# A decoder layer's cross-attention: heads of odd and even units share one output projection, row maxima one group to a slot

## The diff under test

The values get one more column of ones at the left. For even units the weighing takes a head's 16 dimensions and the ones behind them, as before, and leaves them in rows 0 to 16 of a quarter. For odd units it takes 32 columns, which leaves the dimensions in rows 16 to 31 and the sums in row 15. VectorE then merges an odd unit into the upper rows of the even one, with a predicated copy; the sums likewise. Logarithm, reciprocal, normalisation and the output projection run on two merged pairs in place of four units. Of the row maxima, one group goes to each of slots 8 to 11 and 0 to 6, where two slots had two groups and the first came in slot 9. The split of the context in two parts moves from slots 1 and 4 to slot 7, and ScalarE's copy of the maxima (mT) from slot 8 to slot 7.

```diff
+    upper = np.repeat((row[:, None] % 32 >= DK).astype(np.int32), 2 * S, axis=1)
...
+def dims_of(v):
+    return v[:, 1:NH * VW + 1].rearrange("p (h d) -> p h d", h=NH)[:, :, 0:DK]
+def weighed(v, h):
+    first, last = (h * VW + 1, (h + 1) * VW + 1) if h // 4 % 2 == 0 else ((h + 1) * VW - 2 * DK, (h + 1) * VW)
+    return v[:, first:last]
...
-    MAXIMA = {9: (2, (0,)), 10: (2, (1, 2)), 11: (2, (3,)), 0: (1, (4,)), 1: (1, (5,)), 2: (1, (6,)), 3: (1, (7,)), 4: (1, (8,)), 5: (1, (9, 10))}
+    MAXIMA = {**{8 + g: (2, (g,)) for g in range(4)}, **{g - 4: (1, (g,)) for g in range(4, GROUPS_OF)}}
...
                 for i in range(4):
-                    mm = pe.matmul(pv_bank[32 * i:32 * i + VW, u * S:(u + 1) * S], V[k][:, j, c, u * 4 + i, :], PT[...],
+                    v = weighed(V[k][:, j, c, :], u * 4 + i)
+                    mm = pe.matmul(pv_bank[32 * i:32 * i + v.shape[1], u * S:(u + 1) * S], v, PT[...],
...
-                                for u in range(UNITS):
-                                    mm = pe.matmul(misc[0:S, 0:E], aN[:, u * S:(u + 1) * S], wo[:, u, :], start=(u == 0), stop=(u == UNITS - 1))
+                                for w in range(2):
+                                    mm = pe.matmul(misc[0:S, 0:E], aN[:, w, :], wo[:, w, :], start=(w == 0), stop=(w == 1))
...
-                        if slot == 1 and there(b + 4, B):
+                        if slot == 7 and there(b + 4, B):
                             high(dve, ctxp[j][0][:, :], ctxr[:, :]).then_inc(s["ctx_high"], 1)
-                        if slot == 4 and there(b + 4, B):
                             dve.wait_ge(s["ctx_high"], b + 5)
                             dve.tensor_tensor(ctxp[j][1][:, :], ctxr[:, :], ctxp[j][0][:, :], ALU.subtract).then_inc(s["ctx_low"], 1)
...
-                            dve.stream_shuffle(zb[:, :], aT[:, :], [DK] * 32).then_inc(s["zb_done"], 1)
+                            for r in range(2):
+                                dve.stream_shuffle(zb[r][:, :, :], by_unit[:, :, r, :], [DK - r] * 32).then_inc(s["zb_done"], 1)
+                            dve.wait_ge(s["zb_done"], b * 4 - 2)
+                            dve.copy_predicated(zb[0][:, :, :], upper[:, :, :], zb[1][:, :, :]).then_inc(s["zb_done"], 1)
+                        if there(b - 1, B) and slot == 4:
+                            dve.copy_predicated(by_unit[:, :, 0, :], upper[:, :, :], by_unit[:, :, 1, :]).then_inc(s["zb_done"], 1)
...
-                            dve.tensor_tensor(aN[:, :], aT[:, :], rz[:, :], ALU.mult).then_inc(s["aN_done"], 1)
+                            dve.wait_ge(s["zb_done"], b * 4)
+                            dve.tensor_tensor(aN[:, :, :], by_unit[:, :, 0, :], rz[:, :, :], ALU.mult).then_inc(s["aN_done"], 1)
...
-                        if there(b + 1, B) and slot == 8:
+                        if there(b + 1, B) and slot == 7:
                             act.activation(mT[:, :], mx_bank[0][0:NH, 0:S // 2].bitcast(BF16), ACT.Copy).then_inc(s["mT_sb"], 1)
```

More of the change, by code:

```diff
@@ L68, in constants @@
     own_batch = (batch_of[:, None] == np.arange(FT)[None, :] // S).astype(f)
+    upper = np.repeat((row[:, None] % 32 >= DK).astype(np.int32), 2 * S, axis=1)
     own_rows = np.repeat((row[:, None] % LR == np.arange(LR)[None, :]).astype(f)[:, :, None], E // LR, axis=2)
-    return {"c_own_batch": own_batch, "c_own_rows": own_rows, "c_vmask": vmask, "c_ident": ident, "c_masks": np.ascontiguousarray(masks), "c_keep": keep.reshape(128, SEG * S)}
+    return {"c_upper": upper.reshape(128, 2, S), "c_own_batch": own_batch, "c_own_rows": own_rows, "c_vmask": vmask, "c_ident": ident, "c_masks": np.ascontiguousarray(masks), "c_keep": keep.reshape(128, SEG * S)}
 def after(eng, sem, value):
@@ L172, in shared_tiles @@
         + [(f"xp{k}{i}", [128, KE, GT], F32R) for k in range(2) for i in range(2)],
-        [("KS00", [SHIFT_ROW + 1, NH, SC], BF16), ("QS00", [SHIFT_ROW + 1, NH, S], BF16), ("V0", [128, 2, CHUNKS, NH, VW], F32)])
+        [("KS00", [SHIFT_ROW + 1, NH, SC], BF16), ("QS00", [SHIFT_ROW + 1, NH, S], BF16), ("V0", [128, 2, CHUNKS, NH * VW + 1], F32)])
     m.gla = {**g1, **g2}
@@ L297, in values @@
         act.wait_ge(s["v_ps"], i + 1)
-        act.activation(t["V0"][:, 0, i, :, 0:DK], out[:, 0:E].rearrange("p (h d) -> p h d", h=NH), ACT.Identity, scale=t["vmask"][:, i:i + 1]).then_inc(s["v_sb"], 1)
+        act.activation(dims_of(t["V0"][:, 0, i, :]), out[:, 0:E].rearrange("p (h d) -> p h d", h=NH), ACT.Identity, scale=t["vmask"][:, i:i + 1]).then_inc(s["v_sb"], 1)
     if g == 15:
@@ L795, in attention_phase @@
     ctxp = [[m.att[f"ctxp{j}{i}"] for i in range(2)] for j in range(2)]
-    wo = sb("wo", [128, UNITS, E])
+    wo = sb("wo", [128, UNITS // 2, E])
+    upper = sb("upper", [128, 2, S], I32)
     idb = sb("idb", [128, 128], BF16)
@@ L799, in attention_phase @@
     QS = [[sb(f"QS{k}{j}", [SHIFT_ROW + 1, NH, S], BF16) if k or j else m.att["QS00"] for j in range(2)] for k in range(2)]
-    V = [m.att["V0"], sb("V1", [128, 2, CHUNKS, NH, VW])]
+    V = [m.att["V0"], sb("V1", [128, 2, CHUNKS, NH * VW + 1])]
     RING = 6
@@ L809, in attention_phase @@
     aT = sb("aT", [128, W])
[L810 to L813, removed]
+    zb = [sb(f"zb{i}", [128, 2, S]) for i in range(2)]
+    lz = sb("lz", [128, 2, S])
+    rz = sb("rz", [128, 2, S])
+    aN = sb("aN", [128, 2, S])
+    by_unit = aT[:, :].rearrange("p (w r s) -> p w r s", w=2, r=2)
     r2 = sb("r2", [S, E])
@@ L830, in attention_phase @@
     N = PAIRS
-    NW = 7 * 16
+    NW = 8 * 16
     def pieces(p, j):
@@ L864, in _ @@
             sp.dma_start(wo[:, :, :], io["Wo_units"]).then_inc(s["w_here"], 16)
+            sp.dma_start(upper[:, :, :], io["c_upper"]).then_inc(s["w_here"], 16)
             sp.wait_ge(s["ones_done"], 2)
@@ L970, in weigh @@
                 for i in range(4):
-                    mm = pe.matmul(pv_bank[32 * i:32 * i + VW, u * S:(u + 1) * S], V[k][:, j, c, u * 4 + i, :], PT[(j * SLOTS + slot) % RING][:, i * S:(i + 1) * S],
+                    v = weighed(V[k][:, j, c, :], u * 4 + i)
+                    mm = pe.matmul(pv_bank[32 * i:32 * i + v.shape[1], u * S:(u + 1) * S], v, PT[(j * SLOTS + slot) % RING][:, i * S:(i + 1) * S],
                                    start=(c == 0), stop=(c == CHUNKS - 1), skip_group_check=True)
@@ L1054, in _ @@
                     for c in range(CHUNKS):
-                        dve.tensor_copy(V[k][:, j, c, :, DK:DK + 1], vmask[:, c:c + 1].to_broadcast([128, NH, 1]))
+                        dve.tensor_copy(V[k][:, j, c, 0:NH * VW + 1:VW], vmask[:, c:c + 1].to_broadcast([128, NH + 1]))
             def step(p, half, k):
@@ L1073, in step @@
                             apart(dve, m)
-                            dve.stream_shuffle(zb[:, :], aT[:, :], [DK] * 32).then_inc(s["zb_done"], 1)
+                            for r in range(2):
+                                dve.stream_shuffle(zb[r][:, :, :], by_unit[:, :, r, :], [DK - r] * 32).then_inc(s["zb_done"], 1)
+                            dve.wait_ge(s["zb_done"], b * 4 - 2)
+                            apart(dve, m)
+                            dve.copy_predicated(zb[0][:, :, :], upper[:, :, :], zb[1][:, :, :]).then_inc(s["zb_done"], 1)
+                        if there(b - 1, B) and slot == 4:
+                            dve.copy_predicated(by_unit[:, :, 0, :], upper[:, :, :], by_unit[:, :, 1, :]).then_inc(s["zb_done"], 1)
                         if there(b - 1, B) and slot == 6:
@@ L1128, in step @@
                             if slot == 4:
-                                act.wait_ge(s["zb_done"], b)
-                                act.activation(lz[:, :], zb[:, :], ACT.Ln).then_inc(s["lz_done"], 1)
+                                act.wait_ge(s["zb_done"], b * 4 - 1)
+                                act.activation(lz[:, :, :], zb[0][:, :, :], ACT.Ln).then_inc(s["lz_done"], 1)
                             if slot == 5:
@@ L1134, in step @@
                                 after(act, s["aN_done"], b - 1)
-                                act.activation(rz[:, :], lz[:, :], ACT.Exp, scale=-1.0).then_inc(s["rz_done"], 1)
+                                act.activation(rz[:, :, :], lz[:, :, :], ACT.Exp, scale=-1.0).then_inc(s["rz_done"], 1)
                             if slot == 10:
@@ L1162, in step @@
                                 after(act, s["pv_ps"], (q - 3) * SLOTS)
-                                act.activation(V[nk if j == 0 else k][:, 1 - j, i, :, 0:DK], pj[:, 0:E].rearrange("p (h d) -> p h d", h=NH), ACT.Identity, scale=vmask[:, i:i + 1]).then_inc(s["v_sb"], 1)
+                                act.activation(dims_of(V[nk if j == 0 else k][:, 1 - j, i, :]), pj[:, 0:E].rearrange("p (h d) -> p h d", h=NH), ACT.Identity, scale=vmask[:, i:i + 1]).then_inc(s["v_sb"], 1)
             steps(act, -1, 2, N - 4, N + 1, step)
@@ L1619, in laid_out @@
     }
-    wo = np.zeros((4, 32, UNITS, E), np.float32)
```

(4 more changed lines are left out.)

## What the kernel has to compute

```python
x = layernorm(x + gla(x))                       # gated linear attention
q, k, v = heads(x @ Wq + bq), heads(ctx @ Wk + bk), heads(ctx @ Wv + bv)   # 16 heads of 16
attn = softmax(q @ k.T / sqrt(16))              # 112 x 375 for each head
x = layernorm(x + merge(attn @ v) @ Wo + bo)
x = layernorm(x + ffn(x))                       # 256 -> 1024 -> 256, gelu, and a low-rank part
```

## Baseline

| | |
|---|---|
| median of 3 runs | 1103.59 us |
| lowest, highest | 1099.37, 1103.65 us |
| profiled execution | 1099.81 us |
| its span | 1098.0 us |
| TensorE (PE) busy | 933.6 us, 85% |
| VectorE (DVE) busy | 800.9 us, 73% |
| ScalarE (ACT) busy | 578.1 us, 53% |
| GpSimd (POOL) busy | 599.3 us, 55% |

### Profiler output for the unedited kernel

One profiled execution on the slowest core, in us unless ns is written; L12 is line 12 of the kernel. 1 busy time (PEld: TensorE's weight loads), 2 busy tenths in 40 slices (PEclk: granted clock), 3 DMA queues, 4 the chain that ended last, 5 costly groups with the idle time before them and its releaser, 6 DMA issues. The chain is left out here.

```text
span 1098.0 us, 28115 instructions
## 1 busy us (share of the span) xinstructions
PE 933.6 (85%) x9336; PEld 768.3 (70%) x9336; DVE 800.9 (73%) x1526; ACT 578.1 (53%) x1188; POOL 599.3 (55%) x665
## 2 busy tenths in 40 slices
PE   3588888888663899999999999999884799999996
PEld 2577777778552677777777777777663588888886
DVE  3588888888747776677767777767663878888885
ACT  1566665755321566776666767666663223333332
POOL 4767668766657655556555566655301544333343
PEclk9699999999985999999999999999997799999998
DMA  4110101100134776676766676666521100000001
GB/s 130 34 27 18 34 17 33 33 17 17 35 86 121 174 178 151 170 177 154 177 161 157 164 178 164 162 164 168 140 49 54 47 5 22 22 21 20 19 19 34
DMA packets 84132, 97.54 MB, mean 89 GB/s; under 512 B 33074, under 2 KB 77172, under 8 KB 80884
## 3 DMA queue, kind: packets, MB, share of 16 engines
q1 hardware_dynamic: 84068, 96.73, 34.8%
HBM read 68.67 MB, written 27.87 MB: 88 GB/s over the span
## 5 line engine op out<-in xcount | busy, mean ns | idle before, releaser
L1122 ACT ACTIVATE PT<-bank 128x448 f32<-128x448 f32 x384 | 206.8, 550 | 142.1 <-PE bank L1006 138.8
L1088 DVE TENSOR_REDUCE nm<-bank 112x1 bf16<-112x375 f32 (+1 forms) x352 | 246.8, 723 | 33.4 <-PE bank L993 32.1
L993 PE MATMUL bank<-KS,QS 126*112 126x375 bf16 x512 | 148.2, 343 | 18.8 <-DVE nm L1088 11.0
L1006 PE MATMUL bank<-QS,KS 127*128 127x112 bf16 x1536 | 139.2, 213 | 7.0 <-DMA QS<-mT 4.5
L1518 POOL TENSOR_TENSOR hT<-h,hT 128x448 fp32r<-128x448 f32 x64 | 79.2, 1271 | 103.7 <-DVE hT L123 103.7
L123 POOL CAST kp<-kf 128x375 bf16<-128x375 f32 x64 | 45.7, 715 | 153.5 <-ACT kf L1157 139.4
L1006 PEld LDWEIGHTS bank<-QS,KS 127*128 127x128 bf16 x1536 | 98.1, 98 | 42.2 <-ACT PT L1122 8.4
L130 PEld LDWEIGHTS bank<-w,hT 128*112 128x112 f32 x768 | 92.0, 175 | 12.5 <-issue 6.0
L130 PE MATMUL bank<-w,hT 128*112 128x256 f32 x768 | 96.8, 281 | 3.3 <-POOL hT L1518 3.1
L971 PE MATMUL bank<-PT,V 128*17 128x112 f32 x3072 | 98.7, 261 | 0.3 <-ACT aT L1127 0.2
L130 PE MATMUL bank<-xp,w 128*128 128x448 f32 x384 | 92.3, 376 | 1.0 <-DVE w L1444 1.0
(11 more groups left out here) (180 smaller groups left out, 2084.2 us busy)
## 6 DMA issues: line engine op xcount, KB each, us to landing
k_parts<-kp SPq DMA_DIRECT2D x32, 562.5 KB, 4.9
KS<-k_parts SPq DMA_DIRECT2D x32, 562.5 KB, 5.4
KS<-k_parts SPq DMA_DIRECT2D x32, 375.0 KB, 6.1
ctxr<-in_ctxT SPq DMA_DIRECT2D x32, 187.5 KB, 4.5
KS<-k_parts SPq DMA_DIRECT2D x32, 187.5 KB, 6.2
q_parts<-qp SPq DMA_DIRECT2D x16, 336.0 KB, 3.6
QS<-q_parts SPq DMA_DIRECT2D x32, 168.0 KB, 5.7
xT<-in_xT SPq DMA_DIRECT2D x16, 224.0 KB, 2.9
```

The source lines that it names most:

```text
L993: mm = pe.matmul(mx_bank[bank_of(g, h - first)][0:S, 0:SC], QS[kk][jj][0:SHIFT_ROW, h, :], KS[kk][jj][0:SHIFT_ROW, h, :], start=True, stop ...
L1006: mm = pe.matmul(st_bank[slot % 2][:, i * S:(i + 1) * S], KS[k][j][:, u * 4 + i, CHUNK[c]:CHUNK[c] + 128], QS[k][j][:, u * 4 + i, :], star ...
L1088: dve.tensor_reduce(nm[:, first:first + n], src, AX.X, ALU.max, negate=True).then_inc(s["max_done"], 1)
L1122: act.activation(PT[(j * SLOTS + slot) % RING][:, :], st_bank[slot % 2][:, 0:W], ACT.Exp).then_inc(s["pt_done"], 1)
```

## Expected

It took TensorE, busy 48 of 50 us, to bound the attention. Its terms, 32 us less, 4 less and 2 to 3 more, made some 33 us: 1103.6 becomes about 1071 us, range 1060 to 1090.

## Timing with the edit

New time over old: 0.970, so faster.

The kernel after takes 1070.14 us (median of 4 runs, 1065.44 to 1074.1) where the kernel before takes 1103.62 us (median of 4). The ratio is 0.970, 95% interval 0.967 to 0.973: about 33 us faster. The profiled execution after took 1074.1 us with a span of 1072.0 us, the slowest of its four, so the two traces differ by 26 us only.

What follows compares the result with a forecast made beforehand.

Steps and rivals of the forecast that it cites:

- TensorE bounds the stage: In the attention, TensorE, busy 48.4 and 48.0 of 50 us, sets the pace; work removed there comes off almost in full.
- The halved projection: Output projection on TensorE: half of eight passes in 1.98 us go, 0.99 us for each sequence, 32 us for 32 sequences.
- No cost by itself: VectorE's half shuffles, predicated copies and half product: 0.5 to 0.7 us more for a sequence, with over 3 us to spare.
- The order: Context split moved and maxima one group to a slot: TensorE waits less for VectorE, 3 to 6 us in all.
- The wider weight loads: Half of the weighing's weight loads grow from 17 to 32 columns on TensorE; the sum counts 2 to 3 us more.
- The other side: Slots 8 to 10: TensorE waits 1.3 us a sequence for loads and first reduction; about 1113 us; chance of slower 0.05.

## Looking back

### Why the prediction was right on the time and wrong in three of its terms

**The main cause.** The time fell by 33 us (ratio 0.970, 0.967 to 0.973) because TensorE bounds the attention and its output projection got half as long, and because at the same time the row maxima were reordered so that TensorE waits little for VectorE's added work (0.40 us for a sequence and not 1.57). Neither is enough. With the units merged but the maxima, the split and the copy of the maxima in their old slots the kernel took 1116.4 us, slower than the 1103.2 us of the kernel before run beside it. With the new order alone, and four products as before, it took 1090.9 us. In the full change, the projection put back to four products took 1099.4 us, and one group of maxima put back in slot 5 took 1094.9 us, against 1070.1 us: 29 and 25 us lost. The two parts alone add up to nothing (+12 and -12 us), together they make 33 us.

**TensorE bounds the stage: right.** It was busy 48 of 50 us before and after, and the change of a sequence's time follows from TensorE's work and waits: 0.86 us less projection, 0.24 us less of other waits, 0.13 us more wait for maxima give 0.97 us, and 0.93 us was measured in the settled middle of the attention (14.84 to 13.91 us; over all its 31 steps 14.52 to 13.61 us).

**The halved projection, "0.99 us for each sequence, on the path", 32 us: right in kind, a little large.** The weight loads behind the projection start 0.86 us sooner, 28 us for 32 sequences, and the kernel after with four products again gave 29 us back, 0.86 us for each settled sequence. The 1.98 us that was halved includes the end of the last matmul, which overlaps what follows; the time from the projection's start to the next loads' start is the better measure. In the old order the saving came too, but TensorE's waits grew by 1.3 us for a sequence beside it, and the settled pace rose by 0.52 us.

**"No cost by itself" for VectorE's added work: wrong as the work stood, and the step that could have turned the forecast over.** The prediction set 0.5 to 0.7 us more against over 3 us to spare. The work was 1.26 us more (2.57 against 1.31 us): the half shuffles took 411 ns each, just above the estimate, but the first predicated copy took 871 ns on average where 350 to 400 was assumed. And spare time as a sum says nothing of slots 3 to 5. There TensorE needs a reduction that stands behind this work in VectorE's order. In the old order TensorE waited 1.57 us for a sequence, 31.4 us over 20 sequences, against 5.4 us before the merge, which ate up the whole gain. In the new order it still waits 0.40 us, and without the two predicated copies the kernel took 1057.7 us, 12 us less. That rest is not the price of the work. The first copy takes 1.01 to 1.09 us where GpSimd's subtraction began ahead of it, and from 708 us on, in the same run, it begins first, takes 0.42 us, TensorE's wait is absent, and three sequences take 13.39 us each and not 13.91. That is the settled pace without any copies. So in the new order the added work is free, as was forecast, and being held up by GpSimd costs 0.52 us for a sequence.

**The order, "3 to 6 us in all": too small.** Alone it gave 12 us: all of the 0.27 us of waits for maxima for each sequence, where a part was counted, and the 0.24 us at the first group's scores and for the row of maxima from DMA, less 0.18 us of a new wait for ScalarE's eviction of the values (3.8 us over 21 sequences); 0.33 us by this sum, 0.38 us measured (14.52 to 14.14 us; settled 14.84 to 14.42 us). With the merge its worth was from 1116.4 to 1070.1 us, 46 us, of which 25 us are one group moved from slot 5 to 6, while the context split out of slots 1 and 4 is 6 us. How the other 15 us divide between the first group's earlier start, the copy of the maxima and the interplay of these moves stays open.

**The wider weight loads, 2 to 3 us: nearly nothing.** The matmuls with 32 columns were busy 46.2 us, those with 17 columns 45.4 us for the same count; 0.8 us over 29 sequences.

**The other side, at 1113 us: its mechanism did not come.** It was a wait of 1.3 us in slots 8 to 10, for loads and the first reduction. Over 300 us of the kernel after, the list of waits has none of TensorE for a DMA; its 20 waits are all for maxima, 0.40 us each, in slot 5. A kernel slower by this kind of wait does exist, but in slot 5 and in the old order. So that the predicted 1071 us and the measured 1070 us agree to 1 us is in part luck, by terms that balance: 32 us for the passes where it was 28, 2 to 3 us for the loads where it was nearly nothing, 4 us for the order where it gave 12 alone, and nothing for VectorE where the copies cost 12.

### What to carry to other kernels

When engines run in a fixed order of slots, added work on an engine with time to spare is priced by what stands behind it in its own order and who needs that soon, not by its share of the span: here 1.26 us on an engine with 3 us free cost up to 1.3 us on the bound engine. Ask also what the new instruction will run beside: the same copy cost nothing when it began ahead of GpSimd's subtraction and 0.52 us for a sequence when it began up to 0.1 us behind it. When a change takes work from the bound engine and gives it to another, look for the shortest distance between a product of that other engine and its use, and lengthen it in the same change. A part of a change that is slower by itself may still be the larger part of the gain, so test it both alone and by taking it away from the whole.

### What the runs showed of the hardware

The same predicated copy of the sums took from 414 to 1095 ns in the kernel after, median 1016, with nothing of its own changed. The timeline shows GpSimd beside it:

```profile
570.39 0.85 POOL L1232 TENSOR_TENSOR kp<-kr,kp 128x375 bf16<-128x375 f32 x1
570.49 1.03 DVE L1093 COPY_PREDICATED zb<-upper,zb 128x224 f32<-128x224 int32 x1
...
571.41 0.54 DVE L1110 TENSOR_REDUCE nm<-bank 112x1 bf16<-112x375 f32 x1
...
572.00 0.37 PE L1009 MATMUL bank<-KS,QS 126*112 126x375 bf16 x1 [0.41 <-DVE nm L1110]
```

GpSimd's subtraction began 0.10 us before the copy and ended at 571.24; the copy ended at 571.52, 0.28 us later. In the sequences around 514.8 and 542.7 us it ended 0.27 us after GpSimd's subtraction as well. Where the copy began first it took 0.42 us and GpSimd's subtraction 0.94 us in place of 0.85 (the kernel after with the context split back in slots 1 and 4), and GpSimd's subtraction took 1.49 us where VectorE's subtraction began 0.06 us ahead of it and the copy of the values followed straight behind (the merge with the old order). So whichever engine began first ran at its own speed, and the other was held up.

The Trainium skill, page "SBUF — State Buffer", section "SBUF: two separate sides", says that VectorE and GpSimd share a pair of ports which goes to one of them for a whole instruction, and that a VectorE instruction with two SBUF inputs contends for it with a GpSimd instruction that reads SBUF. The traces agree that the order of starting decides: the copy has two such inputs, the mask and the data, and took 1.03 us beside GpSimd's 0.85 and 0.42 us ahead of it. The held copy ended 0.28 us after GpSimd's subtraction, though, less than its own 0.42 us, so by these records some of it passed before GpSimd was done.

The 0.6 us of this hold-up is more than the 0.41 us that TensorE waits for in slot 5, and it makes that wait. The kernel after shows it by itself, later in the same run:

```profile
709.43 0.42 DVE L1093 COPY_PREDICATED zb<-upper,zb 128x224 f32<-128x224 int32 x1
709.47 1.06 POOL L1232 TENSOR_TENSOR kp<-kr,kp 128x375 bf16<-128x375 f32 x1
...
710.52 0.33 PE L1009 MATMUL bank<-KS,QS 126*112 126x375 bf16 x1
```

Here the copy begins 0.04 us ahead of GpSimd's subtraction, and TensorE's scores do not wait. From 443 to 694 us, where the copy is held, the sequences take 13.92 us on average; the three from 707.8 to 748.0 us take 13.39 us each, with the same instructions but for one or two records (375 and 374 of TensorE in two sequences, 49 of VectorE and 23 of GpSimd in both). What shifted the starts there is open. The kernel without the two copies takes 13.39 us as well. So all that the copies still cost in the new order is this hold-up: 0.52 us in each of the 21 of 32 sequences in which the copy took 0.8 us or more is 11 us, beside the 12 us measured. A kernel that keeps GpSimd's subtraction behind the copy in all of them was not tried.
